# Self-attention: one stretch of four blocks for a group's weighted sum, instead of two stretches of two

## The diff under test

The two calls of `weighted` for a group now stand one behind the other in the group's fourth step, right ahead of `totals`; the wait for the values, which stood ahead of the first call, moves with it. The instructions and their operands are the same.

```diff
@@ -619,11 +619,11 @@
                             pe.wait_ge(qk_ready, (part + 2) * PAIRS)
                         scores(part * STEPS + ahead, ahead, slot if ahead < STEPS else 1 - slot)
                     gl = k // KB
-                    if k % (2 * KB) == 1:
+                    if k % (2 * KB) == KB - 1:
                         pe.wait_ge(v_ready, part * (HG // 2) + gl // 2 + 1)
-                    if k % 2 == 1:
-                        weighted(part * HG + gl, gl, k % KB // 2, has_next)
                     if k % KB == KB - 1:
+                        weighted(part * HG + gl, gl, 0, has_next)
+                        weighted(part * HG + gl, gl, 1, has_next)
                         totals(part * HG + gl, gl)
                         if has_next or gl + 2 < HG:
                             turn_maxima(part * HG + gl + 2, gl + 2)
```

## What the kernel has to compute

```python
def _L0_attn_ref(x, wq, wk, wv, wo):
    xq = jnp.einsum('bsh,oh->bso', x, wq)
    xk = jnp.einsum('bsh,oh->bso', x, wk)
    xv = jnp.einsum('bsh,oh->bso', x, wv)
    # (bsz, N_HEADS, seqlen, HEAD_DIM), by reshape alone
    ...
    scores = jnp.einsum('bhid,bhjd->bhij', xq, xk) * SCALE
    scores = jax.nn.softmax(scores, axis=-1)
    out = jnp.einsum('bhij,bhjd->bhid', scores, xv)
    out = out.reshape(bsz, seqlen, N_HEADS * HEAD_DIM)
    return jnp.einsum('bso,ho->bsh', out, wo)
...
x = x + _L0_attn_ref(_layernorm(x, axis=-1), wq, wk, wv, wo)
x = x + _L0_xattn_ref(_layernorm(x, axis=-1), ctx, ctx, ...)
x = x + _L0_ffn_ref(_layernorm(x, axis=-1), ...)
```

## The kernel as it stood

| | us |
|---|---|
| time, median of 3 runs | 885.4 |
| time, lowest and highest | 883.1 to 888.08 |
| the profiled execution's own time | 888.41 |
| its span in the profile | 886.6 |
| TensorE matmul busy | 811.4 (92%) |
| TensorE weight loads busy | 566.3 (64%) |
| VectorE busy | 597.5 (67%) |
| ScalarE busy | 455.8 (51%) |
| GpSimd busy | 361.7 (41%) |

### One profiled run, no edit

One profiled execution on the slowest core, in us unless ns is written; L12 is line 12 of the kernel. 1 busy time (PEld: TensorE's weight loads), 2 busy tenths in 40 slices (PEclk: granted clock), 3 DMA queues, 4 the chain that ended last, 5 costly groups with the idle time before them and its releaser, 6 DMA issues. The chain is left out here.

```text
span 886.6 us, 15683 instructions
## 1 busy us (share of the span) xinstructions
PE 811.4 (92%) x4884; PEld 566.3 (64%) x4884; DVE 597.5 (67%) x1388; ACT 455.8 (51%) x927; POOL 361.7 (41%) x300
## 2 busy tenths in 40 slices
PE   3499999999899999899999996799998589999998
PEld 2266566665565665665665556566655468888887
DVE  5579588597397696596795657567684765555554
ACT  4477566486386575475675454154645342323322
POOL 5055555455355455355455565157675130000000
PEclk9799999999899999899999997599999579999999
DMA  4111201202102102002012027300000000000000
GB/s 145 36 43 24 61 15 35 48 19 55 27 20 51 35 20 67 16 19 66 20 25 61 18 54 167 109 0 1 1 1 0 1 0 1 13 0 12 0 12 12
DMA packets 38209, 29.01 MB, mean 33 GB/s; under 512 B 13536, under 2 KB 37344, under 8 KB 38000
## 3 DMA queue, kind: packets, MB, share of 16 engines
q1 hardware_dynamic: 38128, 28.03, 12.4%
HBM read 10.19 MB, written 1.05 MB: 13 GB/s over the span
## 5 line engine op out<-in xcount | busy, mean ns | idle before, releaser
L323 POOL TENSOR_TENSOR p_sum<-p_sum,probs 128x512 f32<-128x512 f32 x128 | 163.8, 1280 | 137.7 <-ACT probs L365 134.4
L426 DVE TENSOR_REDUCE neg_max<-scores 128x1 fp32r<-128x512 f32 x256 | 173.3, 685 | 64.4 <-PE scores L566 63.0
L365 ACT ACTIVATE probs<-scoresT 128x512 f32<-128x512 f32 x256 | 152.6, 597 | 85.1 <-PE scoresT L608 78.1
L584 PE MATMUL out_and_sum<-probs,vals_self 128*64 128x256 f32 x1024 | 140.3, 396 | 0.0
L320 POOL TENSOR_TENSOR p_sum<-probs 128x512 f32<-128x512 f32 x64 | 81.7, 1277 | 126.0 <-ACT probs L365 126.0
L604 PE MATMUL scoresT<-qk 128*128 128x512 f32 x256 | 115.4, 451 | 5.5 <-issue 5.5
L566 PE MATMUL scores<-qk 128*128 128x512 f32 x256 | 103.3, 406 | 8.8 <-DMA qk<-qk 8.4
L608 PE MATMUL scoresT<-q_lo,keys_ones 128*128 128x512 f32 x256 | 103.3, 403 | 8.1 <-ACT q_lo L384 6.5
L584 PEld LDWEIGHTS out_and_sum<-probs,vals_self 128*64 128x64 f32 x1024 | 62.7, 137 | 65.7 <-issue 25.2
L1239 ACT ACTIVATE gate<-g 128x512 f32<-128x512 f32 x72 | 42.9, 597 | 118.1 <-PE u L1360 118.1
L1314 DVE TENSOR_TENSOR hidden<-gate,u 128x512 f32<-128x512 f32 x72 | 49.3, 687 | 76.9 <-ACT gate L1239 76.7
(11 more groups left out here) (204 smaller groups left out, 1446.4 us busy)
## 6 DMA issues: line engine op xcount, KB each, us to landing
qk<-qk SPq DMA_DIRECT2D x128, 64.0 KB, 2.0
keys_ones<-qk SPq DMA_DIRECT2D x128, 64.0 KB, 2.0
ctx_rep<-in_ctxT SPq DMA_DIRECT2D x4, 616.0 KB, 7.6
up<-in_up SPq DMA_DIRECT2D x2, 1024.0 KB, 6.8
x_res<-in_x SPq DMA_DIRECT2D x4, 256.0 KB, 3.5
down<-in_down SPq DMA_DIRECT2D x1, 1024.0 KB, 8.9
out<-x_res SPq DMA_DIRECT2D x4, 256.0 KB, 2.3
attn<-in_wqT SPq DMA_DIRECT2D x1, 512.0 KB, 5.3
```

Source lines behind the costliest of these rows:

```text
L323: pool.tensor_tensor(total, total, probs[:, ml % PB, :], ALU.add)\
L365: act.activation(probs[:, ml % PB, :], st[:, ml % 2, :], ACT.Exp, scale=DH ** -0.5).then_inc(p_ready, 1)
L426: dve.tensor_reduce(neg_max[:, ml // KB % 4, ml % KB * GT:ml % KB * GT + 1], sc[:, ml % 2, :], AX.X, ALU.max, negate=True).then_inc(max_re ...
L584: pe.matmul(ov[DH * odd:DH * odd + DH, gl % 2, 0:HALF], vals[:, gl, b, :], probs[:, (gl * KB + b) % PB, HALF * odd:HALF * odd + HALF], sta ...
```

## On the chip

New time over old: 0.987, so faster.

| | before | after |
|---|---|---|
| time, median of 4 runs each, us | 886.51 | 874.06 |
| lowest and highest, us | 883.1 to 888.08 | 872.03 to 875.75 |
| the profiled execution's own time, us | 888.41 | 872.87 |
| its span, us | 886.6 | 871.1 |

The ratio of after to before is 0.987, with a 95% interval from 0.983 to 0.991: the change makes the kernel 12.45 us (1.3%) faster by the medians.

The account below looks back on a forecast made before the run. TensorE, busy for all of 32.00 us in projection steps, sets the pace; 0.29 us a group saves 18.6 us in 64 groups, less about 4 us lost in 28, leaving about 14 us: 871.0 us, 863 to 881 in 8 of 10 cases.

Parts of the forecast that it names:

- 0.19 us for the way in and out: Per group: a stretch of two blocks alone costs 1.10 us, two followed by the denominators 0.91 us; the difference is saved.
- 0.10 us for the first matmul behind: Per group: the first matmul behind a stretch holds the next back by 0.34 us, against 0.24 us elsewhere.
- the 28 groups with projections: Query and key projection groups: ScalarE and VectorE must keep up with denser scores; 0.15 us lost each, about 4 us.
- ScalarE is late for the fourth step: Projection groups: ScalarE, with a projection's copies between two exponentials, may be late there; within the 0.15 us lost a group.
- the 36 other groups: Groups without query and key projections: 0.29 us saved each, with no loss taken off.
- The other side: Projection groups each wait 0.5 us for ScalarE or VectorE: 28 lose 14 us, others gain 10; about 889 us; no separate chance.

## Afterwards

### Why the prediction was right in its mechanism, and where a term was off

The cause is the number of times that TensorE goes over from full-width matmuls (128 columns of weights) to a half-width stretch (64 columns) and back. With the same matmuls, a group without query and key projections took about 6.63 us with one stretch, 6.94 us with two and 7.30 us with three, and two stretches put at other steps than before brought the kernel back to 886.14 us, the time before the change.

Where each piece lies is seen in the starts of the matmuls. The way in: a stretch starts 0.32 us behind the last full-width matmul, where another full-width one starts 0.23 us behind. The way out: two blocks take 1.01 us when full-width matmuls follow and 0.91 us when the denominators, of the same form, follow. And the first full-width matmul behind holds the next back by 0.34 instead of 0.24 us. Each piece is about 0.10 us. From the kernel before, with the weight loads:

```profile
280.85 0.39 PE L566 MATMUL scores<-qk 128*128 128x512 f32 x1
...
281.17 0.63 PEld L584 LDWEIGHTS out_and_sum<-probs,vals_self 128*64 128x64 f32 x8 [0.36 <-issue]
281.17 1.08 PE L584 MATMUL out_and_sum<-probs,vals_self 128*64 128x256 f32 x8
...
282.18 0.19 PEld L604 LDWEIGHTS scoresT<-qk 128*128 128x128 f32 x1 [0.39 <-issue]
...
282.29 0.19 PEld L608 LDWEIGHTS scoresT<-q_lo,keys_ones 128*128 128x128 f32 x1
...
282.52 0.40 PE L608 MATMUL scoresT<-q_lo,keys_ones 128*128 128x512 f32 x1
```

The weight load shows where the pipeline breaks. Between full-width matmuls it runs ahead, under the matmul before (282.29 for 282.52); at both ends of a half-width stretch it begins only together with its own matmul (281.17 and 282.18), and has stood idle for 0.36 and 0.39 us; the brackets give this time, and "issue" says that the profile shows nothing it waited for. In the Trainium skill, TensorEngine Tiling (Array Packing), Key Properties, this is a sentence: "Changing tiling mode (not just tile) drains the TensorE". The traces here agree, with 0.30 to 0.36 us for a stretch, way in and out together.

There is a rival: the stretch differs from the scores not only in width, for its operands are declared float32 and those of the scores float32r. The output projection (L554) tells the two apart, since it is float32 and of full width. In the changed kernel it stands behind full-width matmuls, and its weights are loaded ahead; it starts 0.24 us behind the scores:

```profile
229.60 0.39 PE L566 MATMUL scores<-qk 128*128 128x512 f32 x1
229.61 3.77 PEld L554 LDWEIGHTS projected<-woT,attn 128*128 128x128 f32 x32
...
229.84 3.73 PE L554 MATMUL projected<-woT,attn 128*128 128x128 f32 x32
```

Its loads stand idle only once in the execution, behind the last half-width denominators; in the kernels that put a half-width stretch into the third step, right ahead of it, they do so at all eight places. First the kernel before, then that with four blocks in the third step (us in total, times, longest):

```profile
PEld projected L554 <- issue: 0.4, 1, 0.4
PEld projected L554 <- issue: 3.1, 8, 0.4
```

So it is the change of width, not the number format.

Point by point:

- That a group saves 0.29 us by two terms, 0.19 us for the way in and out and 0.10 us for the first matmul behind: right. Measured 0.30 us where nothing else pressed, as in the first groups of most parts and in those with value projections (from about 6.94 to about 6.63 us in twelve of fourteen).
- That the 28 groups with projections lose about 0.15 us of that: right in place, size and the engines named. They gained 0.12 us, so they lost 0.18 us. ScalarE is late for the fourth step, as was said: weight loads of the transposed scores waited 10.5 us for exponentials in the whole execution, some 3.4 us of it in these groups, against 0.7 us before. Behind it stands VectorE, which needs 7.22 us for such a group: with the two copies put behind the next exponential, the first of these groups fell to 6.82 us, the others settled at 7.2 us, and the kernel took 878.59 us, against 874.06 us with the change alone.
- That the 36 other groups bring the full 0.29 us: the step that failed. The group right behind the projections gained only 0.11 us. TensorE's weight load waits there for copies of the queries (0.4 us in six of seven parts, never before the change), and the transfers that make them start when VectorE, running late, has done its last subtraction. The last part gained almost nothing (6.18 to 6.13 us a group). It waits for ScalarE's rows of maxima as before, 0.65 us a group; new are 0.32 us a group for exponentials, and 0.39 us for VectorE's maxima in three of the five groups. So of the 17.4 us that 0.29 us each would bring in the 60 groups measured that hold no jump of the loop, 9.9 us came: 7.5 us were lost, not 4. Of these, 4.8 us lie in the projection groups, 1.3 us behind them and 1.2 us in the last part.
- That the time came within 3 us of the forecast is partly luck. The forecast saving was 14.4 us; the mechanism brought about 10.5 us, and the medians differ by 12.45 us. In the profiled executions, whose spans differ by 15.5 us, the two places where the loop jumps back were 4.0 us faster, of which the change itself explains 0.6; the last section tells what was seen there. So some 10.5 us are the change's by its mechanism, 3.4 lie at these two places, and about 2 us in the layers behind, which the change does not touch; 0.5 us were lost ahead of the first group. Part of this is the profiled execution of the kernel before, at 888.41 us longer than all four runs of the result: with two stretches put at other steps, which saved nothing, the profiled execution was still 1.9 us shorter than it at these places and 2.7 us shorter in the layers behind.
- The other side, 0.5 us of waits in each projection group, did not come with this change. A loss of nearly that size is possible: with four blocks in the third step and the denominators in the fourth, those groups took 7.58 us instead of 7.17, and the kernel 898.62 us.

### What to carry to other kernels

Count how often TensorE changes between full-width and half-width matmuls in the inner loop, and lay those of one form side by side: each change there and back cost 0.3 us here, which a busy share of 100% hides, since the starts of the matmuls show it and their busy time does not. Before counting the whole gain, add up the next engine's work in its fixed order in the busiest stretch: VectorE was busy for 90% of the projection stretch before, and of the 0.30 us only 0.12 us came through there. A small wait that shows after a change need not be worth removing: without it the next limit was reached at once, and later input for the engine behind made the whole slower (878.59 instead of 874.06 us).

### What the runs showed of the hardware that was not expected

At the two places where the loop over the parts jumps back, TensorE stands still for 2.5 to 3.0 us with nothing that it waits for in the profile ("issue"), and behind that its granted clock is 0.50 for a few microseconds (230.5 to 235.0 us before, 226.1 to 228.8 us after). The first group of part 3, busy times and granted clock (the last number but two); first before:

```profile
225.82:242.65 16.83, 13.82 (x86) 9.14 (x84) 5.49 (x12) 4.43 (x10) 4.39 (x4) 0.80 0.08 19
```

and after:

```profile
221.96:236.51 14.55, 11.81 (x86) 8.73 (x84) 5.34 (x12) 4.44 (x10) 3.97 (x4) 0.88 0.11 27
```

The same group elsewhere takes 11.7 us before and 11.4 us after, at a clock of 1.00. Behind the pause full-width matmuls start 0.43 us apart, not 0.23, which goes with the lower of the two levels (1.2 and 2.4 GHz); over the group the clock is 0.80 before and 0.88 after the change. How long that lasts differed from kernel to kernel, 14.59 to 16.58 us for these groups: 14.59 and 15.22 us in two kernels whose TensorE has the same order, and 15.63 us with two stretches put at other steps, where the other groups took as long as before the change. So this part of the difference can't be put down to the change, and no run was made to separate it.
